# A graph layer on one core: own words' gathers issued ahead of the compact one, the variance by ScalarE, own diagonals by GpSimd, and the stages behind the compact gather one slot sooner

## What was changed

- The own words' index (`own_sh`, `own_i0`, `own_li`, `own_J`) is computed by list operations of its own, ahead of the ranks; their two gathers stand five slots after the comparison. The compact gather stays six slots after it and has its own semaphore.
- `pack` and `find` stand in the slot of the comparison instead of the next one; `product`, `dot`, `exp`, `mask`, `spread`, `sum` and all behind them stand one or two slots sooner. The lists are placed anew: the last of them (`red` to `J`) stand behind `find` of the slot that is two after the batch's last tile.
- `bn_stats` and `bn_aggr` of VectorE are gone: the sum of the row comes with `total` (`accum_out`), and ScalarE squares the centred row with `accum_out`.
- The diagonal matrix of the own weight (`dself`) is written by GpSimd's `tensor_scalar` instead of a ScalarE activation.
- The order of the work in a slot changes on all engines.

```diff
@@ -43,15 +43,16 @@
 ROWS = 4
 
 
-AFTER = {"pack": 1, "find": 1, "gather": 6, "product": 7, "dot": 8, "exp": 8, "mask": 9, "spread": 10, "sum": 11,
-         "total": 11, "square": 12, "moments": 12, "var": 13, "shift": 14, "out": 15}
+AFTER = {"own": 9, "pack": 0, "find": 0, "gather": 5, "compact": 6, "product": 6, "dot": 6, "norm": 6, "last": 7, "mask": 7, "exp": 7, "one_hot": 9, "one_hot_v": 8, "spread": 9, "sum": 10, "total": 10, "square": 10, "centre": 10, "deviation": 11, "var": 11, "log": 12, "shift": 13, "out": 14}
 
 OC_V = 14
 
+
 LISTS = [
-    [[], ["p0"], ["r1", "mn"], ["p1", "sm"], ["r2", "d0", "p2", "d1"], ["r3", "lt"], ["v16", "v32"], ["rank"], ["code"], []],
-    [[], ["offc", "end"], ["ge"], ["R"], [], [], ["einf", "s1"], ["hit"], ["hk"], ["red", "sh", "i0"]],
-    [["li", "J"], [], [], [], [], [], [], [], [], []],
+    [[], [], [], [], [], [], [], [], ["mn", "sm"], ["p0", "r1", "d0", "d1", "p1"]],
+    [["r2"], [], ["own_sh", "own_i0", "p2"], ["r3", "lt", "own_li"], ["v16", "v32"], ["own_J", "rank"], ["code"],
+     ["offc", "end"], [], ["ge"]],
+    [["R"], [], [], [], ["einf", "s1"], [], ["hit", "hk"], ["red", "sh", "i0", "li", "J"], [], []],
 ]
 LIST_OPS = [op for part in LISTS for group in part for op in group]
 
@@ -96,7 +97,7 @@
 
     def batches(s, slot):
 
-        return [b for b in range(NB) if last[b] + 1 + slot == s]
+        return [b for b in range(NB) if last[b] + slot == s]
 
     def listed(b, op):
         return len(LIST_OPS) * b + LIST_OPS.index(op) + 1
...
-        junk = sb("junk", [P, 2, D])
+        junk = WT
+        junk_c = sb("junk_c", [P, D])
         junk_a = sb("junk_a", [P, 2, D], BF16)
         dot = sb("dot", [P, T, CH])
         nn = sb("nn", [P, 2, CH])
         sim = sb("sim", [P, T, CH])
         we = sb("we", [P, T, CH])
         wm = sb("wm", [P, T, DIRECT])
-        dg = sb("dg", [P, 2, CH, P])
+        dg = sb("dg", [P, 2, DIRECT, P])
+        dself = sb("dself", [P, 3, P])
         Oc = sb("Oc", [P, 2, P])
         st = sb("st", [P, 2, 6])
-        mv = sb("mv", [P, T, 2])
+        usum = sb("usum", [P, T])
+        centre = sb("centre", [P, T])
+        dev = sb("dev", [P, T])
+        mv = sb("mv", [P, 2, 2])
         dsq = sb("dsq", [P, T])
         ve = sb("ve", [P, T])
         nm = sb("nm", [P, T])
...
@@ -394,24 +403,35 @@
             norms(1)
             pool.wait_ge(rows_stored, 16 * NC)
 
+            def gather(t, c, landed):
+
+                pool.indirect_dma_start(
+                    out=G[:, t % GR, c, :], out_offset=None, in_=wh_rows,
+                    in_offset=bass.IndirectOffsetOnAxis(ap=J[:, t, c:c + 1].bitcast(U32), axis=0),
+                    bounds_check=N - 1, oob_is_err=False).then_inc(landed, 16)
+
             for s in range(SLOTS):
-                for t in [t for t in tiles(s, "spread") if t < OC_V]:
+                for t in tiles(s, "gather"):
+                    wait(pool, list_s, listed(batch_of[t], "own_J"))
+                    wait(pool, out_done, t - GR + 1)
+                    for c in range(DIRECT):
+                        gather(t, c, gathered[t % GR])
+                for t in tiles(s, "compact"):
+                    b = batch_of[t]
+                    wait(pool, list_s, listed(b, "J"))
+                    if t == BATCHES[b][0] and b + 2 < NB:
+                        norms(b + 2)
+                    gather(t, DIRECT, compacted[t % GR])
+                for t in tiles(s, "own"):
+                    wait(pool, self_s, 6)
+                    wait(pool, out_done, t - 2)
+                    pool.tensor_scalar(dself[:, t % 3, :], ident[:], wself[:, t:t + 1], None, ALU.mult).then_inc(dself_s, 1)
+                for t in [t for t in tiles(s, "one_hot") if t < OC_V]:
                     wait(pool, exp_s, t // 2 + 1)
                     wait(pool, list_s, listed(batch_of[t], "einf"))
                     wait(pool, out_done, t - 1)
                     pool.tensor_scalar(Oc[:, t % 2, :], row1_no[:], einf[:, t, E_ROW:E_ROW + 1], we[:, t, 2:3],
                                        ALU.is_equal, ALU.mult).then_inc(o_ready, 1)
-                for t in tiles(s, "gather"):
-                    b, g = batch_of[t], t % GR
-                    wait(pool, list_s, listed(b, "J"))
-                    if t == BATCHES[b][0] and b + 2 < NB:
-                        norms(b + 2)
-                    wait(pool, out_done, t - GR + 1)
-                    for c in range(CH):
-                        pool.indirect_dma_start(
-                            out=G[:, g, c, :], out_offset=None, in_=wh_rows,
-                            in_offset=bass.IndirectOffsetOnAxis(ap=J[:, t, c:c + 1].bitcast(U32), axis=0),
-                            bounds_check=N - 1, oob_is_err=False).then_inc(gathered[g], 16)
 
         @block.tensor
         def _(pe):
...
@@ -449,11 +469,12 @@
 
                 for t in tiles(s, "sum"):
                     g, o = t % GR, out_ps[t % 2][:, 0:D + 1]
-                    wait(pe, diag_s, 3 * t + 3)
+                    wait(pe, dself_s, t + 1)
                     wait(pe, wh_kept, T)
                     wait(pe, u_s, t - 1)
                     wait(pe, dsq_s, t - 1)
-                    pe.matmul(o, dg[:, t % 2, 2, :], Wh[:, t, 0:D + 1], start=True, stop=False)
+                    pe.matmul(o, dself[:, t % 3, :], Wh[:, t, 0:D + 1], start=True, stop=False)
+                    wait(pe, diag_s, DIRECT * t + DIRECT)
                     for c in range(DIRECT):
                         pe.matmul(o, dg[:, t % 2, c, :], G[:, g, c, 0:D + 1], start=False, stop=False)
                     wait(pe, o_ready if t < OC_V else o_set, t + 1 if t < OC_V else t - OC_V + 1)
@@ -470,6 +491,19 @@
             for s in range(SLOTS):
                 for t in projected(s):
                     project(t)
+                for b in batches(s, 2):
+                    offsets(b)
+                sums(s)
+                for t in tiles(s, "product"):
+                    b = batch_of[t]
+                    j = t - BATCHES[b][0]
+                    wait(pe, list_s, listed(b, "R"))
+                    wait(pe, last_s, t - 1)
+                    pe.matmul(a_ps[t % 2][:, 0:D], R[:, b % 3, j, :], Wh[:, t, 0:D], start=True, stop=True).then_inc(a_done, 1)
+                for t in turned(s):
+                    rowed(t)
+                for b in batches(s, 2):
+                    select(b)
                 for t in tiles(s, "pack"):
                     if t == 0:
                         pe.wait_ge(const_done, 2)
@@ -481,19 +515,6 @@
                         pe.matmul(pack_ps[t % 2][:, 0:WORDS], bit_w[:, q, :], mask[:, t % 2, q * WORDS:q * WORDS + WORDS],
                                   start=q == 0, stop=False)
                     pe.matmul(pack_ps[t % 2][:, 0:WORDS], ones_b[:], bias_rows[:], start=False, stop=True).then_inc(packed, 1)
-                for b in batches(s, 1):
-                    offsets(b)
-                sums(s)
-                for t in tiles(s, "product"):
-                    b = batch_of[t]
-                    j = t - BATCHES[b][0]
-                    wait(pe, list_s, listed(b, "R"))
-                    wait(pe, dot_s, 3 * (t - 1))
-                    pe.matmul(a_ps[t % 2][:, 0:D], R[:, b % 3, j, :], Wh[:, t, 0:D], start=True, stop=True).then_inc(a_done, 1)
-                for b in batches(s, 1):
-                    select(b)
-                for t in turned(s):
-                    rowed(t)
 
             pe.wait_ge(flag_s, 3)
             pe.matmul(off_ps[:, 0:1], ones[:], flag_f[:, 2:3], start=True, stop=True).then_inc(flag_ps, 1)
...
@@ -578,9 +599,6 @@
                     compare(s, 1)
                 for t in some[cut + 2:]:
                     square(t)
-                for t in tiles(s, "square"):
-                    wait(act, u_s, t + 1)
-                    act.activation(dsq[:, t:t + 1], out_ps[t % 2][:, D:D + 1], ACT.Square, scale=LN_EPS ** 0.5).then_inc(dsq_s, 1)
                 if s == len(PROJ):
                     act.preload_act_table_set("natural_log_exp_and_others")
                     act.wait_ge(self_s, 4)
@@ -588,25 +606,32 @@
                 for t in tiles(s, "spread"):
                     wait(act, mask_s, t // 2 + 1)
                     wait(act, out_done, t - 1)
-                    wait(act, self_s, 6)
-                    for c in range(CH):
-                        weight = wm[:, t, c:c + 1] if c < DIRECT else wself[:, t:t + 1]
-                        act.activation(dg[:, t % 2, c, :], ident[:], ACT.Copy, scale=weight).then_inc(diag_s, 1)
-                for t in pairs(s, "var"):
+                    for c in range(DIRECT):
+                        act.activation(dg[:, t % 2, c, :], ident[:], ACT.Copy, scale=wm[:, t, c:c + 1]).then_inc(diag_s, 1)
+                for t in pairs(s, "deviation"):
+                    wait(act, centre_s, t // 2 + 1)
+                    for k in range(2):
+                        wait(act, dev_s, t + k - 1)
```

(194 more changed lines are left out.)

## The computation

```python
def _L0_gnn_ref(h, adj, W):
    Wh = h @ W.T
    norms = jnp.linalg.norm(Wh, axis=1, keepdims=True)
    sim = Wh @ Wh.T / (norms * norms.T + 1e-8)
    mask = (adj > 0) | jnp.eye(N, dtype=bool)
    alpha = jax.nn.softmax(jnp.where(mask, sim, -jnp.inf), axis=1)
    return alpha @ Wh
x = _layernorm(x + _L0_gnn_ref(x, adj, W), axis=-1)   # adj: int32 (4096, 4096), 1s with probability 0.000488
```

## The kernel as it stood

| what | us |
|---|---|
| time, median of 3 runs (256.1 to 258.56) | 257.73 |
| time of the profiled execution | 258.46 |
| its span | 256.7 |
| busy: PE, PEld | 198.7, 161.3 |
| busy: DVE, ACT, POOL | 181.3, 176.5, 133.0 |
| idle of GpSimd ahead of its gathers (L411) | 29.6 |

### Its profile

How to read it: one execution, slowest core, us unless ns; L and a number is a source line. 1 busy time by engine, 2 the same in 40 slices (tenths; PEclk the granted TensorE clock), 3 DMA queues, 4 the chain that set the end, 5 groups by cost and what they waited for, 6 DMA issues and landing times.

```text
span 256.7 us, 4391 instructions
## 1 busy us (share of the span) xinstructions
PE 198.7 (77%) x1140; PEld 161.3 (63%) x1140; DVE 181.3 (71%) x850; ACT 176.5 (69%) x358; POOL 133.0 (52%) x159
## 2 busy tenths in 40 slices
PE   0999994539857987996998886967677799589970
PEld 0888883438646766785687674755565577377750
DVE  5345453293388558967996895689559969979981
ACT  1367988555765959497969877777777777427682
POOL 7910001002873778388858867770785078777100
PEclk9999999795995997999799999899999889979996
DMA  6999999999999999999999999999999633334313
GB/s 268 428 443 391 416 436 420 429 440 424 419 418 403 414 416 406 411 424 403 412 408 423 417 417 413 419 418 410 420 409 417 276 131 97 100 90 114 89 63 107
DMA packets 15291, 88.94 MB, mean 346 GB/s; under 512 B 3315, under 2 KB 7555, under 8 KB 10144
## 3 DMA queue, kind: packets, MB, share of 16 engines
q1 hardware_dynamic: 9936, 75.76, 71.6%
q0 software_dynamic: 5184, 12.86, 14.0%
q10 hardware_dynamic: 144, 0.02, 0.0%
HBM read 84.26 MB, written 8.42 MB: 361 GB/s over the span
## 4 chain that ended last, share of the span: by engine, by line
DMA 50%; DVE 15%; issue 11%; PE 10%; ACT 6%; POOL 5%; SPq 1%; POOLq 0%; ACTq 0%; DVEq 0%
DMA adjb<-in_adj 40%; DMA G<-wh_rows,J 11%; PE pack_ps L481 5%; POOL G L411 5%; ACT mask L563 4%; DVE junk L820 3%; PE out_ps L458 1%; PE info_bank L445 1%; DVE info L688 1%; DVE X L860 1%; DVE R L775 1%; DVE st L864 1%; DVE Oc L851 1%; PE out_ps L460 1%; PE out_ps L456 1%
## 5 line engine op out<-in xcount | busy, mean ns | idle before, releaser
L411 POOL DMA_INDIRECT G<-wh_rows,J x96 | 104.8, 1092 | 29.6 <-issue 27.3
L563 ACT ACTIVATE mask<-adjb,neg_half 128x1536 bf16<-128x1536 int32 x64 | 97.4, 1566 | 28.2 <-DMA adjb<-in_adj 28.2
L481 PE MATMUL pack_ps<-mask,bit_w 128*128 128x256 bf16 x512 | 71.2, 300 | 30.1 <-ACT mask L563 20.8
L481 PEld LDWEIGHTS pack_ps<-mask,bit_w 128*128 128x128 bf16 x512 | 52.8, 107 | 46.6 <-ACT mask L563 27.2
L427 PE MATMUL out_ps<-WT,X 128*128 128x256 f32 x128 | 29.6, 394 | 6.3 <-DMA X<-in_turned_x 6.3
L458 PE MATMUL out_ps<-G,dg 128*128 128x257 f32 x128 | 33.6, 386 | 0.0
L688 DVE MAX8 info<-pack_ps 128x8 f32<-128x128 f32 x64 | 15.8, 288 | 24.2 <-PE pack_ps L483 24.1
L820 DVE CUSTOM_DVE_ANT_0 junk<-G,Wh 128x256 f32<-128x256 f32 x64 | 25.6, 418 | 9.3 <-DMA G<-wh_rows,J 9.2
L427 PEld LDWEIGHTS out_ps<-WT,X 128*128 128x128 f32 x128 | 24.8, 198 | 10.4 <-issue 6.3
L458 PEld LDWEIGHTS out_ps<-G,dg 128*128 128x128 f32 x128 | 24.9, 195 | 3.7
L660 DVE COPY Wh<-out_ps 128x256 f32<-128x256 f32 x32 | 13.6, 424 | 16.2 <-PE out_ps L427 16.2
(11 more groups left out here) (103 smaller groups left out, 295.2 us busy)
## 6 DMA issues: line engine op xcount, KB each, us to landing
adjb<-in_adj SPq DMA_DIRECT2D x32, 2048.0 KB, 20.4
wh_rows<-Wh POOLq DMA_DIRECT2D x4, 1032.0 KB, 13.8
X<-in_turned_x SPq DMA_DIRECT2D x4, 1024.0 KB, 8.0
out<-X SPq DMA_DIRECT2D x32, 128.0 KB
G<-wh_rows,J POOLq DMA_INDIRECT x96, 7.5
WT<-in_turned_w SPq DMA_DIRECT2D x1, 256.0 KB, 2.8
adj_d<-in_adj_own ACTq DMA_DIRECT2D x1, 16.0 KB, 3.0
```

The lines of the kernel that those rows point to most:

```text
L411: pool.indirect_dma_start(out=G[:, g, c, :], out_offset=None, in_=wh_rows, in_offset=bass.IndirectOffsetOnAxis(ap=J[:, t, c:c + 1].bitcast ...
L481: pe.matmul(pack_ps[t % 2][:, 0:WORDS], bit_w[:, q, :], mask[:, t % 2, q * WORDS:q * WORDS + WORDS], start=q == 0, stop=False)
L563: part = act.activation(mask[:, t % 2, lo:lo + QA // 2], adjb[:, t % NA, lo:lo + QA // 2], ACT.Sign, bias=neg_half[:, 0:1])
```

## Forecast, written ahead of the run

The prediction took the adjacency stream as the bound until about 200 us, then GpSimd in the tail: 3.5 - 5.2 + 4.2 + 1.0 - 3.5 - 0.8 + 0.5 = -0.3, with the slot about 1.7 us less, so 256 us, range 249.5 to 261.

## On the chip

The kernel now needs 13.2% more time.

The kernel after took 291.68 us (median of four runs, 290.89 to 297.49) against 257.48 us: a ratio of 1.132 with a 95% interval of 1.126 to 1.138, so 34 us slower.

The account below looks back on a forecast made before the run.

Parts of the forecast that it names:

- Until about 200 us the adjacency stream fills the DMA engines, and nothing in the change takes bytes away. The tail is what it can shorten.: Before about 200 us: DMA engines full, bytes unchanged; only the tail after it, with GpSimd's 24 gathers and 18.1 us drain, can shorten.
- The depth falls by a slot: Whole kernel: one slot taken out, some of which should show where GpSimd waits; a gain of 1.4 us in the sum.
- GpSimd sets the tail: Tail: GpSimd, with 24 gathers one every 1.30 us from 206.18 to 238.59 us, sets the end rather than nearly full VectorE.
- seven diagonals of 0.6 us cost 4.2 us there: GpSimd's tail: seven own diagonals stand among the remaining gathers, estimated at 0.6 us each with one operation, 4.2 us more.
- the last gather ends 2.5 us later: GpSimd's tail: index 3.5 us later, own gathers done earlier 5.2 us less, diagonals 4.2 us more; last gather 2.5 us later.
- a later stream: Adjacency stream: the four early gathers delay it by about 1 us, counted as 1.0 us more.
- The work behind the last gather gets 3.8 us shorter: Drain: dot products 3.5 us less, ScalarE's diagonals 0.8 us less, centred square in series with the mean 0.5 us more.
- The compact index comes later because it stands behind `find`: Tiles 24 to 27: index behind the find that ended at 207.98 us, so near 209 us, 3.5 us later.
- VectorE's saved work (the moments) would count if VectorE set the end: Tail: VectorE loses moments of 6.3 and 2.7 us, about 2.5 given back; 6 to 8 us if VectorE sets the end.
- The strongest way to the other side: Tail: diagonals take the full 0.90 us and slip between gathers with gaps, index 5 us late; about 261 us.

## Afterwards

### Why the prediction was wrong

The forecast was 256 us, within 249.5 to 261 us, and 291.7 us were measured. The main cause: with everything behind the compact gather a slot sooner, VectorE reads a gathered row in the slot in which the gather is issued (the norms) or in the next one (the compact product), and a gather takes 7 to 8 us to land while the stream of `adj` fills the DMA engines. VectorE waited 57.0 us for gathers, against 9.2 before. In its program order the comparison of the next tile stands behind those waits, and the comparison is what frees a buffer of the stream. So the stream itself slowed from 414 to 344 GB/s between 60 and 200 us, and a batch of four tiles took 29 to 31 us instead of 22 to 26. With the norms moved back alone the kernel took 279.4 us; with all that follows the compact gather a slot later, TensorE's product for the compact list too, and all else of the change left in (below: with the distance given back), 262.5 us, with the stream at 414 GB/s again. Of the 34 us lost, 29 came from that distance.

- **"Until about 200 us the adjacency stream fills the DMA engines, and nothing in the change takes bytes away. The tail is what it can shorten."** This is the step that failed. It took a stretch bound by DMA for one that stays bound by DMA. Its rate holds only as long as each engine gets around a slot within the 6 us that the stream took for a tile (the indices of two neighbouring batches of four tiles came 24.1 us apart). Of the 39.1 us between the spans of the two profiled executions, 37.3 lie ahead of VectorE's comparison of the last tile, and only 1.8 in the tail, for which the whole sum was made.
- **The depth falls by a slot, as a gain and at no price.** The prediction counted the slot taken out as a gain, of 1.4 us in its sum, and never asked what the slot had held apart. It held the compact gather and its use apart. The row that could have told was there before: a median of 7.5 us from a gather's issue to its landing over the run and 8.1 us beside the stream, longer than the 6 us that a slot lasted, so that two slots of distance mostly covered it and one or none could not. VectorE already waited 9.2 us for gathers in the kernel before, where its first product stood two slots behind them, which says that two slots left little to spare.
- **GpSimd sets the tail; seven diagonals of 0.6 us cost 4.2 us there, and the last gather ends 2.5 us later.** A diagonal took 0.63 us (median; 0.76 on average). With the distance given back the last gather was issued 2.2 us later than before. That looks like the forecast 2.5 us, but the forecast counted a later stream apart from it, at 1.0 us, and of the measured 2.2 us, 1.2 are the later comparison of the last tile: the near match is in part luck. Putting the diagonals back on ScalarE brought 3.0 us there, not 4.2. In the kernel as changed the same step brought 11.4 us (one run): VectorE's waits for gathers fell by 8.3 us, and TensorE had waited 6.5 us for GpSimd's diagonals; how much each counted isn't separated. The 24 gathers of the kernel before came one every 1.36 us on average between the first and last start, not 1.30.
- **The work behind the last gather gets 3.8 us shorter** (one product instead of three, two diagonals instead of three, the centred square). It didn't: from the end of the last gather's issue to the end of the span it was 18.6 us in the changed kernel and 18.1 before, with a slot less.
- **The compact index comes later because it stands behind `find`.** The order was read rightly, but only for the last batch, and weighed at 3.5 us once. With the distance given back the index of tiles 24 to 27 was computed at 208.6 us, 3.3 us later than before, close to the forecast 3.5. But every batch has such an index: in the kernel after GpSimd waited for it ahead of the first compact gather of each batch of four, for 0.2 to 4.5 us, and the stalls came right behind that gather. No run changed the places of the lists alone, so its share isn't separated.
- **VectorE's saved work (the moments) would count if VectorE set the end.** Its busy time fell by 3.9 us in all, and its idle time grew by 43 us (from 75.4 to 118.4 us of the span); no gain was seen. With the distance and the diagonals given back, what was left of the change (own gathers first, counting in the slot of the comparison, the variance by ScalarE) took 259.5 us against 257.9, still 0.7% slower. Which part of it costs that 1.7 us stays open.
- **The strongest way to the other side** was named as slow diagonals and a late index, with 261 us. Its place was wrong, in the tail, and so its size. The range ended at 261, and that bound had no term for a stall that returns with each batch of four tiles.

The rival cause, an overloaded GpSimd, adds to the loss but isn't needed for it, as two numbers tell: with the diagonals off GpSimd and the slots as changed, the kernel took 280.3 us, and VectorE still waited 48.7 us for gathers (one run); and the kernel before with nothing changed but the place of the norms, in the slot of their gathers, took 300.3 us (one run).

The Trainium skill, page "DMA: Bandwidth & Descriptors", section "Anatomy of one DMA — SWDGE (gpsimd) path", puts a DMA of GpSimd at about 2.0 us plus the bytes at 436 GB/s; for the 91 KB that a gather moved on average (5.46 MB in 60 gathers) that makes an estimate of 2.2 us. The traces come near it in the tail, where the median was 2.8 us, and not beside the stream, where it was 7.0 and 8.1 us. The same page, section "Queues, rings and completion order", says that each DMA engine goes round its queues a packet at a time; the longer landing beside a busy queue agrees with that, but no run here separates it from other reasons.

### What to carry to other kernels

In a kernel whose engines walk through slots in program order, count for each asynchronous transfer the slots between issue and first use, and hold that time against the landing time under the load of that stretch, not against that of a quiet one. Look for every reader, the small ones above all: here a 0.16 us operation on six columns read the row a slot ahead of the main one. A stretch that is bound by a stream stays so only while nothing that frees the stream's buffers waits behind such a read.

### What was not expected of the hardware

- A gather's landing depended strongly on what else ran: a median of 8.1 us while the DMA engines moved 414 GB/s (70 to 195 us of the kernel before), 7.0 us at 333 GB/s (80 to 230 us of the kernel after), and 2.8 us in the tails of both kernels at 87 and 103 GB/s. In the stall shown, it was 10.1 us until VectorE went on.
- GpSimd's `tensor_scalar` on 128x128 f32 took a median of 0.63 us with one operation and 0.80 us with two, so that the second operation added little.
- TensorE's granted clock between 60 and 200 us was 0.85 with the stalls and 0.93 before, as a share of 2.4 GHz, so it was at the lower of its two levels for a longer part of the time. It was lower behind the pauses: packings of 16 matmuls took 3.5 to 3.6 us behind pauses of 6.0 to 8.1 us (five times), and 1.9 us in sixteen other cases between 60 and 235 us, ahead of which TensorE had stood still for 1 us at most; two took 2.9 and 3.2 us without a pause right ahead. TensorE's busy time in all was 206.6 us against 198.7, and no run tells how much of these 7.9 us the stalls passed on to the time.
